# A token-shift expert layer on one core: the first half chunk of tokens is rounded by GpSimd, the opening loads and the token list's way back are reordered

### What is the reference?

```python
xprev = jnp.concatenate([shift_state[:, None, :], x[:, :-1]], axis=1)
dxprev = xprev - x
xk = x + dxprev * time_maa_k
xr = x + dxprev * time_maa_r
e_idx = token_ids.reshape(N).astype(jnp.int32) * HASH_PRIME % E
onehot = (e_idx[:, None] == jnp.arange(E)[None, :]).astype(jnp.int32)
pos = jnp.take_along_axis(jnp.cumsum(onehot, axis=0), e_idx[:, None], axis=1)[:, 0] - 1
keep = pos < C
slot = jnp.where(keep, e_idx * C + pos, E * C)
buf = jnp.zeros((E * C + 1, D)).at[slot].set(xk.reshape(N, D))
h = jnp.square(jax.nn.relu(jnp.einsum('ecd,edf->ecf', buf[:E * C].reshape(E, C, D), w_key)))
expert_out = jnp.einsum('ecf,efd->ecd', h, w_value)
y = jnp.concatenate([expert_out.reshape(E * C, D), zeros])[slot].reshape(B, T, D)
r = jax.nn.sigmoid(jnp.einsum('btd,ed->bte', xr, w_recept))
return x + r * y
```

### Which lines change?

GpSimd makes the high part of the first half chunk (`s_first_high`), ScalarE that of the second half alone. VectorE finishes the first half's mix ahead of the second half's difference. SP issues each token load of group 0 ahead of its wait for an earlier weight load, moves the load of the token ids behind the first load of group 1, and issues the read-back of the token list at group 12 (GpSimd did it). GpSimd gathers the second expert's pairs ahead of the first expert's rows. The routing's last step is at chunk 50 and no longer 51, FIRST_XK begins one chunk sooner, and ScalarE makes a chunk's sigmoids ahead of its copies of the first expert's tokens.

```diff
--- before.py
+++ after.py
@@ -73,11 +73,12 @@
 
 
     PE_COUNT, PE_DROP = 7, 12
-    DVE_ROUTE = (1, 3, 4, 5, 6, 7, 8, 9, 11, 12, 13, 14, 17, 51)
-
-
-
-    FIRST_XK = (57, 58, 59, 60, 61, 62, 63, 63)
+    DVE_ROUTE = (1, 3, 4, 5, 6, 7, 8, 9, 11, 12, 13, 14, 17, 50)
+
+    ROWS_BACK = 12
+
+
+    FIRST_XK = (56, 57, 58, 59, 60, 61, 62, 63)
     FIRST_KEY = (46, 49, 52, 55)
 
 
@@ -229,6 +230,7 @@
         s_base = sem("s_base")
         s_base_half = sem("s_base_half")
         s_mix = sem("s_mix")
+        s_first_high = sem("s_first_high")
         s_rhi = sem("s_rhi")
         s_rlo = sem("s_rlo")
         s_R = sem("s_R")
@@ -264,7 +266,13 @@
 
         def await_high(eng, n, halves=2):
 
-            eng.wait_ge(s_rhi, 2 * n + halves if n < 2 else n + 3)
+
+            if n == 0:
+                eng.wait_ge(s_first_high, 1)
+                if halves == 2:
+                    eng.wait_ge(s_rhi, 1)
+            else:
+                eng.wait_ge(s_rhi, 1 + halves if n == 1 else n + 2)
 
         block = ctx.enter_context(nc.Block())
 
@@ -301,16 +309,18 @@
             sp.dma_start(xT[:, 0, 0, 0:1 + HALF], xs_t[0:P, 0:1 + HALF]).then_inc(s_x_half, 16)
             sp.dma_start(xT[:, 0, 0, 1 + HALF:1 + C], xs_t[0:P, 1 + HALF:1 + C]).then_inc(s_x[0][0], 16)
             sp.dma_start(wr_raw[:, 0, HALF:D], w_recept_t[0:P, HALF:D]).then_inc(s_wrec[0], 16)
+            load_group(0, 1)
+            sp.dma_start(wr_raw[:, 1, :], w_recept_t[P:2 * P, :]).then_inc(s_wrec[1], 16)
+            for k in range(2, KD):
+
+
+                load_group(0, k)
+                sp.wait_ge(s_wrec[k - 2], 16)
+                sp.dma_start(wr_raw[:, k, :], w_recept_t[k * P:(k + 1) * P, :]).then_inc(s_wrec[k], 16)
+            load_group(1, 0)
+            sp.dma_start(id_i, ids.rearrange("b (q j) -> (b q) j", j=J)).then_inc(s_ids, 16)
+            sp.wait_ge(s_wrec[KD - 2], 16)
             for k in range(1, KD):
-
-                if k >= 2:
-                    sp.wait_ge(s_wrec[k - 2], 16)
-                load_group(0, k)
-                sp.dma_start(wr_raw[:, k, :], w_recept_t[k * P:(k + 1) * P, :]).then_inc(s_wrec[k], 16)
-                if k == 1:
-                    sp.dma_start(id_i, ids.rearrange("b (q j) -> (b q) j", j=J)).then_inc(s_ids, 16)
-            sp.wait_ge(s_wrec[KD - 2], 16)
-            for k in range(KD):
                 load_group(1, k)
             sp.dma_start(maak[:, :], maa_k[:, :]).then_inc(s_maak, 16)
             for n in range(RAW_SLOTS):
@@ -318,6 +328,12 @@
             for k in range(KD):
                 load_group(2, k)
             for g in range(G):
+                if g == ROWS_BACK:
+
+                    for i in range(4):
+                        sp.wait_ge(s_put[i], 16 * J // 4)
+                    sp.dma_start(tok_q[:, :], slot_tok.rearrange("(r a) o -> r (a o)", r=BLOCK).unsqueeze(0)
+                                 .to_broadcast([Q, BLOCK, Q * A])).then_inc(s_tok, 16)
                 if g + X_SLOTS < G:
                     for k in range(KD):
                         load_group(g + X_SLOTS, k)
@@ -338,6 +354,10 @@
             pool.iota(residue[:, :], [[unhash, E]], base=0, channel_multiplier=0).then_inc(s_table, 1)
             pool.wait_ge(s_maar, 16)
             pool.tensor_scalar(keep_r[:, :], maar[:, :], -1.0, 1.0, ALU.mult, ALU.add).then_inc(s_keep, 1)
+
+
+            pool.wait_ge(s_mix_half, 1)
+            pool.tensor_copy(xr_hi[:, 0, 0, 0:HALF], mix[:, 0, 0:HALF]).then_inc(s_first_high, 1)
             pool.memset(segment[:, :, :], 1.0).then_inc(s_zero, 1)
             pool.wait_ge(s_zero, 1)
             pool.memset(segment[:, :, 0:1], 0.0).then_inc(s_table, 1)
@@ -394,17 +414,13 @@
             for j in range(J):
                 pool.indirect_dma_start(slot_tok, bass.IndirectOffsetOnAxis(place[:, j:j + 1], 0),
                                         tok_id[:, j:j + 1], None).then_inc(s_put[j % 4], 16)
-            for i in range(4):
-                pool.wait_ge(s_put[i], 16 * J // 4)
-            pool.dma_start(tok_q[:, :], slot_tok.rearrange("(r a) o -> r (a o)", r=BLOCK).unsqueeze(0)
-                           .to_broadcast([Q, BLOCK, Q * A])).then_inc(s_tok, 16)
             pool.wait_ge(s_rows, 1)
             gather_pairs(0)
+            await_mixed(pool, G * KD - 1)
+            gather_pairs(1)
             pool.wait_ge(s_row_tok, Q)
             for t in range(ST):
                 gather_cur(0, t)
-            await_mixed(pool, G * KD - 1)
-            gather_pairs(1)
             for t in range(ST):
                 pool.wait_ge(s_store[t], 16 * G)
             for t in range(ST):
@@ -508,9 +524,8 @@
             act.wait_ge(s_wrec[0], 16)
             act.copy(wr_hi[:, 0, HALF:D], wr_raw[:, 0, HALF:D]).then_inc(s_wrhi, 1)
             halves = (slice(0, HALF), slice(HALF, C))
-            for i, h in enumerate(halves):
-                act.wait_ge(s_mix_half, i + 1)
-                act.copy(xr_hi[:, 0, 0, h], mix[:, 0, h]).then_inc(s_rhi, 1)
+            act.wait_ge(s_mix_half, 2)
+            act.copy(xr_hi[:, 0, 0, HALF:C], mix[:, 0, HALF:C]).then_inc(s_rhi, 1)
             act.wait_ge(s_x[0][1], 16)
             act.wait_ge(s_keep, 1)
             for h in halves:
@@ -534,9 +549,6 @@
                         split_xr(g + 1, k)
                     if g * KD + k in FIRST_KEY:
                         split_weight(FIRST_KEY.index(g * KD + k))
-                    for i, at in enumerate(FIRST_XK):
-                        if at == g * KD + k:
-                            split_first_xk(i)
 
 
 
@@ -546,6 +558,9 @@
                         sigmoids(g, (1, 2, 3))
                     elif g > LATE_TILES and k == 0:
                         sigmoids(g - 1, (1, 2, 3))
+                    for i, at in enumerate(FIRST_XK):
+                        if at == g * KD + k:
+                            split_first_xk(i)
             sigmoids(G - 1, (1, 2, 3))
 
 
@@ -771,8 +786,8 @@
                 for i, h in enumerate(halves):
                     dve.wait_ge((s_x_half, s_x[0][0])[i], 16)
                     dve.tensor_tensor(mix[:, 0, h], xT[:, 0, 0, h], here[i], ALU.subtract).then_inc(s_diff, 1)
-                dve.wait_ge(s_maar, 16)
-                for i, h in enumerate(halves):
+                    if i == 0:
+                        dve.wait_ge(s_maar, 16)
                     dve.wait_ge(s_diff, i + 1)
                     dve.scalar_tensor_tensor(mix[:, 0, h], mix[:, 0, h], maar[:, 0:1], here[i],
                                              ALU.mult, ALU.add).then_inc(s_mix_half, 1)
```

### What does the profiler show before the change?

The page is one execution under the profiler, slowest core; times in us unless marked ns, Lnnn a source line. Parts: engine busy times, 40 slices in busy tenths (PEclk is TensorE's granted clock), DMA queues, the critical chain, the costliest instruction groups (busy, mean ns, idle before and its releaser), DMA issues.

```text
span 883.9 us, 10848 instructions
## 1 busy us (share of the span) xinstructions
PE 876.1 (99%) x3852; PEld 721.6 (82%) x3852; DVE 724.6 (82%) x1030; ACT 412.7 (47%) x653; POOL 581.1 (66%) x530
## 2 busy tenths in 40 slices
PE   8999999999999999999999999999999999999997
PEld 6888888788888888888888888888888888888886
DVE  7985456779898989898989898989898888989862
ACT  7666567454444444434343435353535353535350
POOL 1047774777686777777778777776777776772411
PEclk9999999999999999999999999999999999999999
DMA  8866657785758485848485857575757575765521
GB/s 285 281 198 193 203 193 243 216 281 163 268 161 281 148 285 156 296 150 287 150 288 173 266 175 262 175 261 175 259 181 250 185 247 191 239 189 180 172 91 47
DMA packets 76245, 186.56 MB, mean 211 GB/s; under 512 B 13952, under 2 KB 14464, under 8 KB 76192
## 3 DMA queue, kind: packets, MB, share of 16 engines
q1 hardware_dynamic: 46064, 101.67, 35.7%
q0 software_dynamic: 29840, 84.08, 28.3%
q10 hardware_dynamic: 288, 0.13, 0.1%
HBM read 152.24 MB, written 33.59 MB: 210 GB/s over the span
## 4 chain that ended last, share of the span: by engine, by line
PE 80%; POOL 11%; issue 4%; DMA 2%; DVE 2%; ACT 0%; POOLq 0%; ACTq 0%; DVEq 0%
PE acc L862 26%; PE acc L864 26%; PE acc L863 26%; POOL slot_tok L395 7%; POOL pair_even L380 2%; POOL pair_odd L380 2%; DMA tok_q<-slot_tok 1%; DMA pair_odd<-pairs,row_pair 0%; POOL xrow L360 0%; DMA wr_raw<-w_recept_t 0%; PE acc L878 0%; DMA slot_tok<-tok_id,place 0%; PE acc L882 0%; PE acc L886 0%; DVE hid L749 0%
## 5 line engine op out<-in xcount | busy, mean ns | idle before, releaser
L862 PE MATMUL acc<-wv_hi,h_hi 128*128 128x512 f32 x512 | 199.3, 389 | 0.2 <-DVE h_lo L753 0.2
L862 PE MATMUL acc<-xk_hi,wk_hi 128*128 128x512 f32 x512 | 199.5, 390 | 0.0
L864 PE MATMUL acc<-xk_hi,wk_lo 128*128 128x512 f32 x512 | 199.4, 389 | 0.0
L490 ACT ACTIVATE hid<-acc 128x512 f32<-128x512 f32 x128 | 76.6, 599 | 262.9 <-PE acc L864 262.9
L863 PE MATMUL acc<-wv_lo,h_hi 128*128 128x512 f32 x512 | 199.3, 389 | 0.0
L864 PE MATMUL acc<-wv_hi,h_lo 128*128 128x512 f32 x512 | 199.2, 389 | 0.0
L863 PE MATMUL acc<-xk_lo,wk_hi 128*128 128x512 f32 x512 | 199.2, 389 | 0.0
L380 POOL DMA_INDIRECT pair_even<-pairs,row_pair x128 | 145.0, 1133 | 45.6 <-issue 38.7
L380 POOL DMA_INDIRECT pair_odd<-pairs,row_pair x128 | 142.2, 1111 | 39.0 <-issue 39.0
L387 POOL DMA_INDIRECT out<-xrow,row_tok x64 | 79.0, 1234 | 91.2 <-DVE xrow L764 77.8
L749 DVE TENSOR_TENSOR hid<-hid 128x512 f32<-128x512 f32 x128 | 88.4, 691 | 48.8 <-ACT hid L490 47.0
(11 more groups left out here) (116 smaller groups left out, 1291.6 us busy)
## 6 DMA issues: line engine op xcount, KB each, us to landing
raw<-w_key SPq DMA_DIRECT2D x64, 512.0 KB, 4.7
raw<-w_value SPq DMA_DIRECT2D x64, 512.0 KB, 4.0
gates<-gate SPq DMA_DIRECT2D x64, 256.0 KB, 2.8
xT<-xs_t SPq DMA_DIRECT2D x63, 256.5 KB, 4.4
pair_even<-pairs,row_pair POOLq DMA_INDIRECT x128, 3.7
pair_odd<-pairs,row_pair POOLq DMA_INDIRECT x128, 3.1
slot_tok<-tok_id,place POOLq DMA_INDIRECT x64, 3.6
xrow<-x,row_tok POOLq DMA_INDIRECT x64, 5.1
```

The lines of the kernel that those rows point to most:

```text
L490: act.activation(hid[:, n % H_SLOTS, :], acc[n % 4][:, :], ACT.Relu).then_inc(s_relu, 1)
L862: pe.matmul(bank[:, :], hi, m_hi, start=first, stop=False)
L864: return pe.matmul(bank[:, :], lo, m_hi, start=False, stop=last)
```

### What were the times without the change?

| | before |
|---|---|
| median of 3 runs (lowest, highest) | 885.25 us (884.84, 886.09) |
| the profiled execution's own time | 885.63 us |
| its span in the profile | 883.9 us |
| PE (TensorE matmul) busy | 876.1 us, 99% |
| DVE (VectorE) busy | 724.6 us, 82% |
| POOL (GpSimd) busy | 581.1 us, 66% |
| ACT (ScalarE) busy | 412.7 us, 47% |
| granted TensorE clock, mean | 0.999 of full speed |

### What was predicted before the run?

TensorE was taken to bound the kernel, busy for 876.1 of 883.9 us. The sum was 885.25 - 0.3 (start) - 0.4 (gate) = 884.55, predicted as 884.6 us, 883.8 to 885.5 in 8 cases of 10.

### Faster or slower?

New time over old: 0.998, so close to no change.

| | before | after |
|---|---|---|
| median of 22 runs each (lowest, highest) | 885.58 us (884.84, 889.73) | 884.43 us (884.02, 886.09) |
| ratio after to before, 95% interval | | 0.998 (0.9973 to 0.9988) |
| span of the profiled execution | 883.9 us | 882.8 us |
| PE busy | 876.1 us | 876.5 us |

The median is 1.15 us lower, 0.13%, and the spread between executions is smaller: 4.9 us from lowest to highest before, 2.1 us after. The medians alone have a ratio of 0.9987; the averages, 886.39 and 884.56 us, lie 1.83 us apart, because 9 of 22 executions took over 886 us before and 1 of 22 after.

A forecast was written before the change was run, and what follows sets the result against it.

The forecast's parts named there:

- The start: At the kernel's start: TensorE's first real matmul at about 5.6 us in place of 5.93, 0.3 us sooner.
- The gate near 172 us: Near the first stage's end: the sigmoid, now ahead of a waiting copy, ends TensorE's wait on a gate, 0.4 us.
- The token list and GpSimd's order: Near chunk 50: VectorE's 1.97 us list wait may grow, but this and GpSimd's new order are off TensorE's path.
- The way to slower: At the start: third chunk's earlier token loads delay weights, 3 x 0.7 us, about 887.4 us; chance of slower 0.05.

### Why was the prediction right in its number and wrong in three of its steps?

The main cause of the gain of 1.15 us in the median (885.58 to 884.43) is that TensorE stands still in fewer places, and two parts of the change carry it. The second expert's pairs, gathered ahead of the first expert's rows, take away a wait at 207 us; that order alone took the kernel from 885.77 to 885.11 us, and its trace shows 0.51 us of it. The new beginning is the other: with the old beginning put back the change took 885.10 us, twice, against 884.43 and 884.42 with the new one. The medians of the parts are each uncertain by some tenths, and needn't add up.

What the new beginning gives has two sides. Most of the 0.67 us in the median goes with a wait near 182 us for the low parts of the first expert's tokens: it costs 0.48 to 0.53 us in all three profiles of the change with the old beginning, and isn't there in three with the new one. Why a beginning at 5 us decides over it is open. And three of twelve times with the old beginning, 884.11 to 884.25 us, are as short as those with the new, so this price needn't stand in every execution. The other side is the longest times, which go with an idle gap of TensorE between its warm-up and its first real product: with nine warm-up matmuls, 28 of 139 executions with the old beginning took over 887 us (24 of them in the kernel before) and none of 44 with the new. An old beginning whose warm-up ran on, with 12 matmuls in place of 9, had no such gap and no time above 887 us either (none of 11), but its median was still 885.17 us. So closing the gap goes with the smaller spread, and doesn't give the median.

**The start, forecast as 0.3 us sooner through ScalarE's shorter queue.** This step failed in what it took the gain to be. The first real matmul did start sooner, at 5.26 us in place of 5.93, and it was the second weight copy that let its weights go, as forecast. Part of this is the weights' landing, which varies by itself: the first real matmul comes between 5.55 and 6.25 us in six profiles with the old beginning, between 5.16 and 5.64 in four with the new. But the start was priced as if the steps behind it kept their length. In the changed kernel's profile the four early matmuls ran at 0.44 us each, the clock's lower level, and the next four started 0.11 us later than before. What the beginning gives isn't a fixed shift: measured side by side, old and new beginning have the same lowest time, 884.11 us, and the old one has a tail. In an execution of 887.47 us with the old beginning, TensorE stood 0.84 us for ScalarE behind its warm-up, and then took 1.84 and 1.71 us for groups of four that otherwise take 1.00 and 0.90, until the clock rose near 10.5 us. The new beginning leaves no gap: the warm-up ends as the first real matmul starts.

The Trainium skill's "TensorE: Matmul & The Clock Gate", section "Part 1: The HAM clock gate", says that the hardware watches TensorE's activity in a window that is "free-running — it doesn't reset when your kernel starts", so that the rise falls at another point in each run. These traces agree that it moves: the same nine warm-up matmuls took 3.42 us in one profile, 3.69 in another and 4.02 in the other six. It moves further here than the ±500 ns that the Trainium skill gives in this section: from within the warm-up, before 4.8 us, to near 10.5 us in the longest execution profiled.

That the gap itself delays the rise is argued and not shown. With three warm-up matmuls fewer the changed kernel rose to 885.51 us, with single times up to 888.51, but there TensorE also did less work early, and no trace of one of those long executions was taken, nor of one of the kernel before. A gap doesn't always cost: of 0.85 and 0.80 us in two profiles with the old beginning, neither was followed by steps at the lower level.

**The gate near 172 us, forecast as 0.4 us.** The mechanism was right: the sigmoid moved ahead of the copy that waits for VectorE, and TensorE's wait for it is gone. The size was off: the listed wait of 0.38 us cost 0.64 us in the starts of the matmuls. And the gain wasn't one that the order could bring by itself: with the sigmoids moved alone the kernel took 885.76 us against 885.77, since TensorE then stood near 182 us for the first expert's low parts and gave 0.50 us back. The forecast missed this second limit 10 us further on. The change also makes those low parts one chunk sooner, but that alone doesn't pass the limit: with the old beginning put back 0.48 to 0.53 us are lost there, and only the three profiles with the new beginning have no wait left.

**The token list and GpSimd's order, forecast as off the path.** For the list this held: VectorE's wait for it fell from 1.97 to 0.17 us and TensorE had time in hand there. For the order of the gathers the step failed. A wait of 0.2 us at 207 us stood in TensorE's list of waits before, and was left out; behind it lay 1.17 us in which VectorE stood for the second expert's pairs. It cost 0.46 us in that trace, and with GpSimd's order alone changed the median fell by 0.66.

**The way to slower, moved-up loads that delay the weights.** The second chunk's weights did come later (their copy starts at 7.46 in place of 6.81 us, with a wait for the transfer), but within the time in hand: TensorE has no wait there.

That the forecast of 884.6 us lies 0.17 us from the measured 884.43 is luck. By the two profiles the forecast took 0.4 us too much for the start, 0.24 too little for the gate, and left out a wait of some 0.5 us: a gain too small by 0.34 us. Against that, the 885.25 us that it set out from, the median of three executions, lay 0.33 us below the 885.58 of all 22.

### What carries over to other kernels?

Price a wait of TensorE by the starts of the matmuls around it, not by the listed wait: here 0.38 listed cost 0.64 us, and 0.23 cost 0.46. When a wait is to go, look for the next operand that TensorE will now reach too early; the sigmoid's move gave 0.64 us at 172 and lost 0.50 at 182. And let the warm-up run into the first real matmul: a gap between them cost nothing at the start of some executions and 2.4 us at the start of another, and times above 887 us came only in kernels whose warm-up can end before the first product is ready. So judge a beginning by the spread of many executions and not by one trace.

### What did the runs show of the hardware that was not expected?

- TensorE's rise from 1.2 to 2.4 GHz comes at another time in each execution, from within the warm-up to near 10.5 us, while the granted clock reads 1.00 throughout; in the long execution it reads so both where four matmuls take 1.71 us and behind the rise.

```profile
8.00:9.80 1.80, 1.80 (x6) 1.00 0.83 284
11.20:14.00 2.80, 2.80 (x14) 1.00 0.95 285
```

  These are the windows of TensorE in that execution: length, busy time and matmuls, granted clock, DMA share, GB/s.
- The change with the old beginning has the wait near 182 us in all of its three profiles, with the new beginning in none of three. In the former VectorE stands 0.5 us for the first pairs, and GpSimd issues the first of their gathers more slowly: from the first to the eighth 10.7 to 10.8 us in place of 9.7 to 10.2. Why a beginning at 5 us shows in gathers at 145 us is open. The beginning doesn't set their pace by itself: put alone into the kernel before, it went with slower gathers, 10.7 us in place of 10.2.
